# Turning x3 on VectorE instead of TensorE, and splitting the sums of the sign products between ScalarE and VectorE

**Profiler page.** One profiled execution on the slowest core, in us unless ns is written; L12 is line 12 of the kernel. 1 busy time (PEld: TensorE's weight loads), 2 busy tenths in 40 slices (PEclk: granted clock), 3 DMA queues, 4 the chain that ended last, 5 costly groups with the idle time before them and its releaser, 6 DMA issues.

```text
span 717.6 us, 11343 instructions
## 1 busy us (share of the span) xinstructions
PE 711.7 (99%) x3702; PEld 619.6 (86%) x3702; DVE 380.0 (53%) x776; ACT 250.4 (35%) x366; POOL 11.5 (2%) x17
## 2 busy tenths in 40 slices
PE   8999999999999999999999999999999999999998
PEld 7999999888888888888888888888888888888887
DVE  5621316756454555555555656555555555556555
ACT  5411215524242424333433334332424242424234
POOL 5100000000000000000000000000000000000000
PEclk9999999999999999999999999999999999999999
DMA  9400247587878878787968787878777778787794
GB/s 332 132 31 29 78 128 249 175 275 250 275 262 265 263 238 291 237 287 226 298 216 300 228 288 246 271 253 267 262 259 255 258 263 271 253 271 253 230 345 180
DMA packets 89517, 170.21 MB, mean 237 GB/s; under 512 B 9762, under 2 KB 14754, under 8 KB 89506
## 3 DMA queue, kind: packets, MB, share of 16 engines
q1 hardware_dynamic: 89218, 169.68, 71.7%
q10 hardware_dynamic: 288, 0.40, 0.2%
HBM read 161.66 MB, written 8.39 MB: 237 GB/s over the span
## 4 chain that ended last, share of the span: by engine, by line
PE 96%; DVE 3%; DMA 0%; ACT 0%; issue 0%; POOL 0%; DVEq 0%; POOLq 0%
PE d_base L926 24%; PE c L891 22%; PE d_m L935 16%; PE r L814 7%; PE r L866 6%; PE c L814 5%; PE r L857 4%; PE c L907 3%; PE d_base L814 2%; PE r L920 2%; PE c L905 1%; DVE q_lo L529 1%; PE c L926 1%; PE r L902 1%; PE r L935 1%; DMA m_raw<-in_w 0%
## 5 line engine op out<-in xcount | busy, mean ns | idle before, releaser
L452 ACT ACTIVATE sign<-mask_in 128x1024 fp32r<-128x1024 int32 x124 | 129.5, 1058 | 226.5 <-DMA mask_in<-in_mask 226.5
L926 PE MATMUL d_base<-q_hi,x3t 128*128 128x512 f32 (+1 forms) x496 | 195.8, 398 | 0.0
L891 PE MATMUL c<-pv_hi,yt 128*128 128x456 f32 (+1 forms) x512 | 182.4, 389 | 0.0
L615 DVE TENSOR_SCALAR sign<-mask_in 128x1024 fp32r<-128x1024 int32 x124 | 84.2, 690 | 127.8 <-DMA mask_in<-in_mask 127.3
L935 PE MATMUL d_m<-sign,x3t 128*128 128x512 f32 x480 | 149.2, 392 | 0.0
L891 PEld LDWEIGHTS c<-pv_hi,yt 128*128 128x128 f32 x512 | 96.2, 188 | 20.5
L926 PEld LDWEIGHTS d_base<-q_hi,x3t 128*128 128x128 f32 x496 | 92.7, 188 | 19.1 <-DVE out_sb L711 3.7
L935 PEld LDWEIGHTS d_m<-sign,x3t 128*128 128x128 f32 x480 | 90.1, 188 | 20.2
L891 PE MATMUL c<-pv_lo,yt 128*128 128x512 f32 (+1 forms) x256 | 97.5, 381 | 0.0
L926 PE MATMUL d_base<-q_lo,x3t 128*128 128x512 f32 (+1 forms) x248 | 96.4, 389 | 0.0
L711 DVE SCALAR_TENSOR_TENSOR out_sb<-d_m,coeff_sb,out_sb 64x512 f32<-64x512 f32 x120 | 90.0, 750 | 5.3
(11 more groups left out here) (127 smaller groups left out, 754.6 us busy)
## 6 DMA issues: line engine op xcount, KB each, us to landing
mask_in<-in_mask SPq DMA_DIRECT2D x248, 512.0 KB, 5.5
x_in<-in_x SPq DMA_DIRECT2D x16, 512.0 KB, 5.7
out_x<-out_sb SPq DMA_DIRECT2D x30, 256.0 KB, 5.4
q_raw<-in_w3t SPq DMA_DIRECT2D x8, 512.0 KB, 5.5
last_mask<-in_mask SPq DMA_DIRECT2D x8, 512.0 KB, 8.7
m_raw<-in_m2ext SPq DMA_DIRECT2D x7, 580.0 KB, 9.4
a_raw<-in_labelers SPq DMA_DIRECT2D x30, 128.0 KB, 2.1
m_raw<-in_w SPq DMA_DIRECT2D x6, 512.0 KB, 3.3
```

Source lines behind the costliest of these rows:

```text
L452: nc.scalar.activation(sign[:, s % RING, :, :], mask_in[:, s % RING, :, :], ACT.Copy, scale=2.0, bias=-1.0).then_inc(sign_odd, 1)
L615: nc.vector.tensor_scalar(sign[:, s % RING, :, :], mask_in[:, s % RING, :, :], 2.0, -1.0, ALU.mult, ALU.add).then_inc(sign_even, 1)
L891: ins = mm(c_ps[h][:, 0:n_cols], yt[:, k, a, :], b[:, k, cols], start=(k == 0 and n == 0), stop=False)
L926: ins = mm(ps, x3t[:, k, a:a + 2, :].rearrange("p b n -> p (b n)"), b[:, k, cols], start=(k == 0 and n == 0), stop=(k == KT - 1 and n == 2))
```

**Timings so far.**

| what | value |
|---|---|
| time, median of 3 runs | 720.44 us (719.31 to 720.74) |
| profiled execution, its own time | 719.44 us |
| span of the profile | 717.6 us |
| TensorE matmuls, busy | 711.7 us (99%) |
| TensorE weight loads, busy | 619.6 us (86%) |
| VectorE busy | 380.0 us (53%) |
| ScalarE busy | 250.4 us (35%) |
| DMA | 170.21 MB, 237 GB/s over the span |
| granted TensorE clock | 1.0 |

**Computes.**

```python
def layer0(x, i, W, A, B):            # i: one of 5 per sample
    return x @ W.T + 0.5 * (x @ A[i]) @ B.T
def layer1(x, c, weights):            # c: one of 16 per sample, (64, 64)
    return einsum('bct,bcd->bdt', x, weights[c])
def layer2(x, lang, W, Wr, A, B):
    logits = x @ Wr.T + 5.0 * one_hot(lang)
    gates = softmax over the top 2 of logits, zero elsewhere
    h = einsum('btd,erd->bter', x, A)
    return x @ W.T + 2.0 * einsum('bter,bte,eor->bto', h, gates, B)
def layer3(x, W, b, coeff, mask):     # mask: (32, 1024, 1024) int32 of 0 and 1
    sign = 2 * mask - 1
    return x @ W.T + b + coeff[:, None, None] * einsum('bsi,bio->bso', x, sign)
x = x + layer0(x, ...)
x = x + layer1(x, ...)
x = x + layer2(x, ...)
x = x + layer3(x, ...)                # out
```

**Modification.**

`turn_x3` is taken out. VectorE's own transpose turns the 32x32 blocks of x3 from PSUM to x3b (`x3_turn`), and VectorE and ScalarE each move eight of sixteen 32-row blocks of a half to their places in x3_raw (`x3_move`), from which x3t is split. The second y product goes to bank r1 instead of r0, so that r0 can be held until x3 is turned. The first four base steps of each output half are issued together in front of the sign products of slice 0 or 8, the front work in `fill` is packed behind slice 3, and several steps of VectorE and ScalarE change their slices. For the sums of an output half ScalarE scales and writes the four half banks of the sign products (`sign_sums`: two to out_sb, two to low_sum, which shares its place with x3b), and VectorE adds three tiles of 128 rows (`finish_half`): the base bank, the bias and low_sum; the base bank is released after the first addition. The last pair keeps the old sums (`finish_last`). The group of columns in r0 grows from 256 to 264, and the x3 group shrinks by as much. Semaphore declarations, the input layout of coeff and renumbered waits of the last pair are left out below.

```diff
...
-    NV = 256
+    NV = 264
+    BLK = 32
...
-    x3n, o_x3n = at("x3n", [P, HALF], F32)
-    a_raw, _ = at("a_raw", [P, 2, KT, RL], F32, o_x3n)
+    x3b, o_x3b = at("x3b", [P, HALF], F32)
+    a_raw, _ = at("a_raw", [P, 2, KT, RL], F32, o_x3b)
+    low_sum, _ = at("low_sum", [P, HALF], F32, o_x3b)
...
-    x3t, _ = at("x3t", [P, KT, 6, TOK], F32R)
+    x3t, o = at("x3t", [P, KT, 6, TOK], F32R)
+    x3_raw, _ = at("x3_raw", [P, KT, 6, TOK], F32, o)
...
-    coeff_sb, _ = at("coeff_sb", [P, PAIRS], F32)
+    coeff_sb, _ = at("coeff_sb", [P, 2, PAIRS], F32)
+    coeff_now, _ = at("coeff_now", [P, 2], F32)
...
+        def quadrant(h, i, j):
+            src = x3b[BLK * i:BLK * i + BLK, :].rearrange("p (k j c) -> p k j c", k=KT // 2, j=4)[:, :, j, :]
+            at_c = BLK * (i % 2)
+            return x3_raw[BLK * j:BLK * j + BLK, 4 * h:4 * h + 4, 3 * (i // 2), at_c:at_c + BLK], src
...
-                    if s == 3 and prefetch:
+                    if s == 4 and prefetch:
                         sp.wait_ge(y_done, 2 * t + 2)
                         load_x(t + 1)
                         load_g(t + 1)
                         sp.wait_ge(a_lo_ok, t + 1)
-                        sp.wait_ge(x3t_done, 2 * t)
+                        sp.wait_ge(moved_act, 2 * t)
+                        sp.wait_ge(moved_dve, 2 * t)
                         load_a(t + 1)
...
-            y_hi(0, 1, r0)
+            y_hi(0, 1, r1)
...
+            def x3_move(t, h):
+                act.wait_ge(x3b_ok, 2 * t + h + 1)
+                for i in range(4):
+                    for j in range(2, 4):
+                        dst, src = quadrant(h, i, j)
+                        ins = nc.scalar.activation(dst, src, ACT.Copy)
+                ins.then_inc(moved_act, 1)
             def x3t_hi(t, h):
-                act.wait_ge(x3t_done, 2 * t + h + 1)
-                hi(x3t[:, 4 * h:4 * h + 4, 1:3, :],
-                   r1[:, :].rearrange("p (k b n) -> p k b n", k=4, b=2)).then_inc(x3t_hi_ok, 1)
-            def x3_out(t, h):
-                act.wait_ge(x3_done, 2 * t + h + 1)
-                if h == 0:
-                    nc.scalar.activation(x3n[:, :], c_ps[0][:, :], ACT.Copy).then_inc(x3n_ok, 1)
-                else:
-                    act.wait_ge(x3t_done, 2 * t + 1)
-                    nc.scalar.activation(x3n[:, 0:HALF - PX], c_ps[1][:, 0:HALF - PX], ACT.Copy)
-                    nc.scalar.activation(x3n[:, HALF - PX:HALF], r0[:, 0:PX], ACT.Copy).then_inc(x3n_ok, 1)
+                act.wait_ge(moved_dve, 2 * t + h + 1)
+                act.wait_ge(moved_act, 2 * t + h + 1)
+                hi(x3t[:, 4 * h:4 * h + 4, 1:3, :], x3_raw[:, 4 * h:4 * h + 4, 0:4:3, :]).then_inc(x3t_hi_ok, 1)
+            def sign_sums(q, h, after_moves):
+                act.wait_ge(slice_used, STEPS * q + KT * (h + 1))
+                act.wait_ge(stored, 16 * (2 * q + h))
+                act.wait_ge(coeff_ok, q + 1)
+                for dst, lo_part in ((out_sb, 0), (low_sum, 1)):
+                    if lo_part:
+                        act.wait_ge(moved_dve, after_moves)
+                    for b, ps in enumerate(back_ps[1:]):
+                        part = 1 - b if lo_part == 0 else b
+                        rows = slice(TOK * part, TOK * part + TOK)
+                        ins = nc.scalar.activation(dst[TOK * b:TOK * b + TOK, :], ps[rows, :], ACT.Copy,
+                                                   scale=coeff_now[rows, b:b + 1])
+                    ins.then_inc(sign_out if lo_part else sign_out_hi, 1)
+            act.sem_inc(sign_out, 1)
...
             def iteration(t, back, prefetch):
                 q = t - 1
                 if back:
                     y_hi(t, 0, r2)
+                    y_hi(t, 1, r1)
+                    x3_move(q, 1)
                     x3t_hi(q, 1)
-                    y_hi(t, 1, r0)
                 for s in range(STEPS):
-                    if s == 15:
-                        x3t_hi(t, 0)
                     if back and s % 2 == 1:
                         to_sign(q if s + AHEAD < STEPS else q + 1, (s + AHEAD) % STEPS)
-                    if s == 6:
+                    if s == 4:
                         act.wait_ge(low_t_done, t + 1)
                         hi(low_t[:, :], r1[:, 0:P]).then_inc(low_hi_ok, 1)
-                    if s == 9:
+                    if prefetch and s == 6:
+                        a_hi(t + 1)
+                    if s == 7:
                         act.wait_ge(route, 11 * t + 2)
                         nc.scalar.activation(ex[:, :], top[:, 0:1], ACT.Exp, scale=-1.0, bias=top[:, 1:2])\
                             .then_inc(ex_ok, 1)
-                    if s == 12:
+                    if back and s == 7:
+                        if prefetch:
+                            act.wait_ge(a_lo_ok, t + 2)
+                        sign_sums(q, 0, 2 * t)
+                    if s == 10:
                         act.wait_ge(gt_done, t + 1)
                         hi(gt_hi[:, :], r2[:, 0:P]).then_inc(gt_hi_ok, 1)
-                    if s == 13:
-                        if prefetch:
-                            act.wait_ge(a_lo_ok, t + 2)
-                        x3_out(t, 0)
+                    if s == 12:
+                        x3_move(t, 0)
+                    if s == 14:
+                        x3t_hi(t, 0)
                     for k in q_at.get(s, []) if not back else []:
                         q_upper(k)
-                    if prefetch and s == 10:
-                        a_hi(t + 1)
-                x3_out(t, 1)
+                if back:
+                    sign_sums(q, 1, 2 * t + 1)
...
+            x3_move(PAIRS - 1, 1)
             to_sign(PAIRS - 1, 5)
             x3t_hi(PAIRS - 1, 1)
...
+            def x3_turn(t, h):
+                dve.wait_ge(x3_done, 2 * t + h + 1)
+                if h == 1 or not (isinstance(t, int) and t == 0):
+                    dve.wait_ge(moved_act, 2 * t + h)
+                    dve.wait_ge(moved_dve, 2 * t + h)
+                    dve.wait_ge(out_ok, 2 * t + h)
+                if h == 0:
+                    nc.vector.transpose(x3b[:, :], c_ps[0][:, :]).then_inc(x3b_ok, 1)
+                else:
+                    nc.vector.transpose(x3b[:, 0:HALF - PX], c_ps[1][:, 0:HALF - PX])
+                    nc.vector.transpose(x3b[:, HALF - PX:HALF], r0[:, 0:PX]).then_inc(x3b_ok, 1)
+            def x3_move(t, h):
+                dve.wait_ge(x3b_ok, 2 * t + h + 1)
+                for i in range(4):
+                    for j in range(2):
+                        dst, src = quadrant(h, i, j)
+                        ins = nc.vector.tensor_copy(dst, src)
+                ins.then_inc(moved_dve, 1)
             def x3t_lo(t, h):
                 dve.wait_ge(x3t_hi_ok, 2 * t + h + 1)
                 tiles = slice(4 * h, 4 * h + 4)
-                ps = r1[:, :].rearrange("p (k b n) -> p k b n", k=4, b=2)
-                lo(x3t[:, tiles, 0:4:3, :], ps, x3t[:, tiles, 1:3, :])
-                lo(x3t[:, tiles, 4:6, :], ps, x3t[:, tiles, 1:3, :]).then_inc(x3t_lo_ok, 1)
+                lo(x3t[:, tiles, 4:6, :], x3_raw[:, tiles, 0:4:3, :], x3t[:, tiles, 1:3, :]).then_inc(x3t_copy, 1)
+                dve.wait_ge(x3t_copy, 2 * t + h + 1)
+                lo(x3t[:, tiles, 0:4:3, :], x3_raw[:, tiles, 0:4:3, :], x3t[:, tiles, 1:3, :]).then_inc(x3t_lo_ok, 1)
...
-            def finish_half(q, h, banks, out_sb, last=False):
-                n = 4 * (2 * q + h)
+            def finish_half(q, h):
+                dve.wait_ge(sign_out_hi, 2 * q + h + 1)
+                nc.vector.tensor_tensor(out_sb[:, :], back_ps[0][:, :], out_sb[:, :], ALU.add).then_inc(base_out, 1)
+                dve.wait_ge(base_out, 2 * q + h + 2)
+                nc.vector.tensor_tensor(out_sb[:, :], out_sb[:, :], bias_sb[:, HALF * h:HALF * h + HALF], ALU.add)\
+                    .then_inc(sum_step, 1)
+                dve.wait_ge(sign_out, 2 * q + h + 2)
+                dve.wait_ge(sum_step, 2 * q + h + 1)
+                nc.vector.tensor_tensor(out_sb[:, :], out_sb[:, :], low_sum[:, :], ALU.add).then_inc(out_ok, 1)
+            def finish_last(q, h, banks, out_sb):
                 dve.wait_ge(slice_used, STEPS * q + KT * (h + 1))
-                if not last:
-                    dve.wait_ge(stored, 16 * (2 * q + h))
                 nc.vector.tensor_tensor(out_sb[:, :], banks[0][:, :], bias_sb[:, HALF * h:HALF * h + HALF], ALU.add)\
                     .then_inc(out_step, 1)
                 for part in range(2):
                     for b, ps in enumerate(banks[1:]):
                         mine = slice(TOK * b, TOK * b + TOK)
                         if b == 0:
-                            dve.wait_ge(out_step, n + (1 if part == 0 else 2))
+                            dve.wait_ge(out_step, 1 if part == 0 else 2)
                         elif part == 1:
-                            dve.wait_ge(out_step, n + 3)
```

(119 more changed lines are left out.)

**Estimate beforehand.** TensorE was taken to bound the kernel where the change acts, 99% busy at full clock. Turns, old wait, small waits, first pair and last pair: 720.4 - 15.0 - 3.7 + 2.0 + 4.0 + 2.5 = 710.2 us, range 704 to 720.

**Effect.** New time over old: 1.0254, so slower.

The changed kernel took 737.66 us (median of 4 runs, 736.88 to 741.38) where the kernel before took 720.22. The ratio is 1.0254, with a 95% interval of 1.0216 to 1.0291: it is slower by 2.5%. The kernel before was timed again beside the later runs (719.44 us with the first four of them, 720.38 with the last two), so their ratios can be compared and their times less well.

A forecast was written before the change was run, and what follows sets the result against it.

The forecast's parts named there:

- The turns of x3: On TensorE, eight turns removed in each pair: about 0.94 us a pair, 15.0 us less over 16 pairs.
- an old wait for the last addition: The base product's wait for the last addition to out_sb should go: 3.7 us less, in 14 waits.
- The chain at the boundary between two iterations: From y_lo to x3t_lo, about 9.5 us behind the front work's end; reordered work gives it about 11.5, so hidden.
- Small waits: An allowance of 2 us added for small waits.
- about 0.4 us of slack: The first half bank's sums have about 0.4 us of slack behind the routing chain.
- The first pair: q_lo for the last two rows stands behind the first half's turn and moves: about 4 us of TensorE idle.
- The last pair: No y, v or x3 work covers the second turn: about 2.5 us more than before.
- The way it could end slower: Small 32-row moves or packed ScalarE waits stall TensorE over 1 us in 14 repeated pairs: about 724 us; slower 0.13.

**Why the prediction was wrong.**

The prediction was 710 us (704 to 720, faster with 0.82), and the kernel took 737.7 us, 2.5% more than before.

The main cause: the changed kernel puts its work closer together and in a new order, and this order puts work that waits for a late DMA ahead of work that TensorE waits for, in the in-order queues of ScalarE and VectorE. The largest piece is the labeler load, the rank 32 matrices of layer 0 for the next pair. Their split into high and low part was moved from slice 10 to slice 6, ahead of the routing, while its load is issued behind four mask loads, x and g. With that load issued ahead of x and g, and the sums and moves as they were, the kernel took 724.9 us instead of 737.7, and every wait in front of slice 8 was gone.

- **The turns of x3 cost TensorE 0.94 us a pair, and an old wait for the last addition 3.7 us in all; both go.** Right. With the order mended, an iteration took 36.0 us where it took 37.3 before, 1.27 us less (0.94 + 0.26 were forecast), and TensorE had no idle time in it. The chain at the boundary between two iterations, from the end of the front work to the low part of x3t, was put at 9.5 us with 11.5 to hide it; in the iteration shown it took 9.9, and TensorE came to x3t after 11.5.
- **Small waits cost 2 us over the whole.** This is the step that failed most. The waits in front of slices 8 and 0 cost 15.3 us (20 waits, 9.9 us recorded and about 0.27 more each), and an iteration of the changed kernel took 37.30 us, as long as before. Two causes. For slice 8 the prediction gave the sums about 0.4 us of slack behind the routing chain; it didn't ask when the labeler load in front of that chain lands. In one iteration the load was issued at 419.4 us, the split was done at 425.3, and the low rank product that the routing needs was ready at 423.9. For slice 0, ScalarE made the signs of a slice whose mask came late, and made them ahead of the sums; with only those signs moved behind the sums, the kernel took 729.1 us and no wait in front of slice 0 was left.
- **The first pair costs 4 us, since the low part of layer 3's weights (q_lo) is made behind the turn and the moves.** The mechanism was right, and the wait for q_lo was 4.2 us, but the part up to the second y product grew by 8.4 us. Missing were 2.5 and 0.6 us of waits for the routing, behind the same late load, and the clock: behind the wait of 2.5 us it was granted 1.2 GHz for 3.4 us, about 1.7 us lost. The same came behind the wait for q_lo, where the y products took 2.94 us instead of 1.95. The size was right by luck in part: with the load first the front work came earlier, and the wait for q_lo was 5.3 us. With the y products started ahead of that wait, the kernel whose other orders had been mended gained 2.0 us more by the medians, and 1.2 by the traces.
- **The last pair costs 2.5 us, as nothing covers the second turn.** Less the three turns that TensorE no longer makes there (1.4 us), that is a part 1.1 us longer; it grew by 7.9. VectorE came to it 5 us after x3 was ready, since the sums of the half before stood in front of it, behind ScalarE and a late mask; waits of 3.0 and 2.3 us followed, each with a stretch at the lower clock behind it (seven sign matmuls took 3.35 us, where eight take 1.98 at 2.4 GHz). Putting only the turn and moves ahead of these sums gained nothing (741.1 us, one wait of 5.3 us for the split instead of the two). Putting the split first as well, in the kernel with the two other orders mended, brought the wait to 1.5 us, kept the clock at 2.4 GHz and the time from 716.6 to 711.4 us (0.996 to 0.9878 of before).
- **The way it could end slower: the small 32-row moves, or the packed waits on ScalarE, stall each iteration by over 1 us, about 724 us.** The second half of that sentence named the place. The stall was 1.1 us an iteration (15.3 us in 14). It was held the less likely case, and its 724 us kept both ends at the 4 and 2.5 us of the sum. The small moves are not the cause: all sixteen are in the 36.0 us iteration, at 0.31 us each on ScalarE and 0.22 on VectorE. Page "VectorE: DVE Perf Modes" of the Trainium skill (section "The three transpose paths") says that VectorE's transpose turns 32x32 blocks only; this kernel agrees, as its turn of 128x448 in 0.65 us had to be followed by the sixteen moves.

The check on the whole: with all orders mended, and the same work, the kernel took 711.4 us, and 709.4 with the y products ahead of q_lo, 0.9845 of before. In the trace of the kernel of 711.4 us the 14 iterations were 15.8 us shorter than before (14.9 forecast), the first pair 4.8 us longer (3.6, with its one turn taken off) and the last pair 1.5 us longer (1.1). So the sum priced the work about rightly, for an order in which no engine stands behind a late load or mask; what it had wrong is that the changed kernel had such an order. Not tried was a place of its own for the labeler matrices: they share one with the turned x3 and with the low part of the sums, and that sharing is what forces their split ahead of the sums.

Also from the rows: the scaled sums took 0.68 us each on ScalarE, where a plain copy of a full 128x512 bank took 0.58 before; the prediction gives no price for them. Page "ScalarE: Activation LUTs" of the Trainium skill (section "What ACT_TABLE_LOAD costs") states 93 ns more for each operand that is a pointer to one value per partition; the 0.10 us here agrees, as the scale is such an operand.

**What to carry to other kernels.**

Whoever moves work forward in an in-order queue has to ask of each item now in front when its data lands, from the issuing engine's line in the timeline, and not only how long it takes. Where two items share one buffer, the one has to be read before the other is written, so its load has to come early in its queue too. Count the first and the last pass of a pipelined loop by themselves: here they held 16.3 of the 17.5 us, and the loop took as long as before only because a real gain and a new stall were of about the same size.

**What the runs showed of the hardware.**

- In every place of these traces where TensorE idled for 2.3 us or more, it ran at the lower clock for a stretch behind it; behind a wait of 1.5 us and behind the twenty of up to 0.9 us it did not. In between it went both ways in one run (the signs of slice 3 behind the sums): behind 2.1 us, followed by 0.6 us more, the clock fell, and behind a wait of 2.2 us in the loop it stayed at 1.0. So the length of the wait alone doesn't tell. Behind the 5.3 us wait in the last pair the mean granted clock was 0.68 over 7 us; behind the 1.5 us wait in its place it stayed at 1.0. The price, by the y products at the start, was 2.94 and 3.75 us for what takes 1.95.
- The issues of SyncE add up. From 412.7 to 421.0 us it issued nine DMAs (four masks, x, two of g, two labelers) with the table reads between them, 0.9 us for each on the mean. Page "DMA: Bandwidth & Descriptors" of the Trainium skill (section "Issuing engines are not separate DMA queues") calls the sequencer's time to initiate a DMA usually small relative to the DMA. The trace agrees for one DMA (0.9 us, against medians of 3.8 to 8.1 us from issue to landing for these four kinds), but not for the row of them: the 256 KB of the labelers waited longer for their turn to be issued (4.5 us from the end of the last mask's issue) than they took to land (3.8 us each, the median). Issued ahead of x and g they took 5.4 us to land, and the order was still worth about 13 us.
